# DLRM tower on one core: whole Gram blocks, moved ids loads, and an eleventh table selected by one-hot matmuls in three turns

### Which function is being tuned?

```python
e = jnp.stack([tbl_0[ids[:, 0]], tbl_1[ids[:, 1]], ..., tbl_25[ids[:, 25]]], axis=1)
combined = jnp.concatenate([dense[:, None, :], e], axis=1)            # 2048 x 27 x 128
inter = jnp.einsum('bfd,bgd->bfg', combined, combined)[:, iu, ju]     # 351 pairs, f < g
z = jnp.concatenate([dense, inter], axis=1)
h = jnp.concatenate([z, dense], axis=1)
h = jnp.maximum(h @ W_top1 + b_top1, 0.0)    # 607 x 512
h = jnp.maximum(h @ W_top2 + b_top2, 0.0)    # 512 x 256
y = h @ W_top3                               # 256 x 1
```

### Which lines change?

In turns 2 to 4 (of 0 to 7) the first table of 1250 rows is selected like the ten others, in ten pieces of 125 rows, and is not gathered; it is loaded and split at the end of turn 0. The one-hot ring has 12 pieces in place of 16. Gathered rows lie in seven buffers of one group each, in place of two buffers of one half. The Gram pieces of 64 matmuls become blocks of 128, and VectorE copies them at other places of its order. The ids of a turn come in parts of 2, 3, 3 and 2 or 3 tables in place of 3, 3, 3 and 1, and their loads stand elsewhere among the writes and reads of z. The ids of the gathers are loaded in two parts.

```diff
-RING = 16
+WITH_EXTRA = (2, 3, 4)
+ROWS = 7
+RING = 12
...
-    PARTS = [(k, min(k + IDS_PART, NS)) for k in range(0, NS, IDS_PART)]
+    PARTS = [(max(k - IDS_PART, 0), k) for k in range(2, NS + 2, IDS_PART)]
...
+    def tables_in(i):
+        return NS + int(i in WITH_EXTRA)
...
     def tables_of(h, g):
+        if g >= GROUPS - 1 and h // 2 in WITH_EXTRA:
+            return NG - GROUP, NG - 1
...
-        rows_sb = sb("rows_sb", [P, 2, NG, D])
+        rows_sb = sb("rows_sb", [P, ROWS, GROUP, D])
...
# SyncE, each turn
-                write_z(i - 1)
                 if i < LAST:
                     load_ids(i + 1, 0)
+                write_z(i - 1)
+                read_z(i - 1, runs[:len(runs) // 2])
+                if i < LAST:
                     load_ids(i + 1, 1)
-                read_z(i - 1)
+                read_z(i - 1, runs[len(runs) // 2:])
...
# GpSimd
-                    if h >= 2:
-                        gp.wait_ge(turned, (h - 2) * GROUPS + min(g, GROUPS - 1) + 1)
+                    if t >= ROWS:
+                        gp.wait_ge(turned, t - ROWS + 1)
...
# VectorE
+            def split_extra_lo():
+                dve.wait_ge(extra_hi, 1)
+                dve.tensor_tensor(table_parts(tab_lo, NS), extra_stage, table_parts(tab_hi, NS).bitcast(F32), ALU.subtract
+                                  ).then_inc(extra_lo, 1)
...
-                    make_onehot(i, 2)
                     copy_gram(2 * i - 2, 1)
                     place_x(i)
-                    for k in range(3, NS):
+                    make_onehot(i, 2)
+                    for k in range(3, tables_in(i)):
...
-                        if k == 5:
+                        if k == 4:
                             copy_gram(2 * i - 1, 0)
-                        if k == 8:
+                        if k == 6:
                             copy_gram(2 * i - 1, 1)
...
                 if i < LAST:
                     make_onehot(i + 1, 0)
+                if i == 0:
+                    split_extra_lo()
+                copy_gram(2 * i, 0)
+                if i < LAST:
                     make_onehot(i + 1, 1)
                 if i:
                     split_z(i - 1)
-                copy_gram(2 * i, 0)
...
# TensorE
-                for q in range(piece * PIECE, (piece + 1) * PIECE):
+                for q in range(HQ):
...
-                for k in range(1, NS):
+                for k in range(1, tables_in(i)):
                     if i and k == 1:
-                        grams(2 * i - 2, 1, 0)
+                        grams(2 * i - 2, 1)
                     select(i, k)
-                    if i and k == 1:
-                        grams(2 * i - 2, 1, 1)
...
                     if i and k == 3:
-                        grams(2 * i - 1, 0, 0)
+                        grams(2 * i - 1, 0)
                     if i >= 2 and k in (6, 7):
                         layer1(i - 2, k - 4)
+                    if i and k == 5:
+                        grams(2 * i - 1, 1)
                     if 5 <= k < 9:
                         turn_rows(2 * i, k - 5)
-                    if i and 4 <= k < 7:
-                        grams(2 * i - 1, (k - 3) // 2, (k - 3) % 2)
...
-                grams(2 * i, 0, 0)
                 turn_rows(2 * i + 1, 0)
                 if i >= 2:
                     layer2(i - 2, 1)
-                grams(2 * i, 0, 1)
+                grams(2 * i, 0)
                 turn_rows(2 * i + 1, 1)
...
-            grams(2 * LAST + 1, 0, 0)
-            grams(2 * LAST + 1, 0, 1)
-            grams(2 * LAST + 1, 1, 0)
-            grams(2 * LAST + 1, 1, 1)
+            grams(2 * LAST + 1, 0)
             layer1(LAST - 1, 3)
+            grams(2 * LAST + 1, 1)
             last_dense()
```

More of the change, by code:

```diff
@@ L23 @@
 UNIT = 512
-SCRATCH = 4096
+SCRATCH = 2048
 def feature_order(sizes):
     chosen = sorted(range(len(sizes)), key=lambda t: (sizes[t], t))[:SELECTED]
-    return [t for t in range(len(sizes)) if t not in chosen], chosen
+    extra = min((t for t in range(len(sizes)) if t not in chosen), key=lambda t: (sizes[t], t))
+    return [t for t in range(len(sizes)) if t not in chosen + [extra]] + [extra], chosen
 def pair_order(F):
@@ L59, in build_dlrm @@
     HQ = QUAD // 2
-    PIECE = HQ // 2
     ZC = -(-NPAIR // P)
@@ L64, in build_dlrm @@
     VP = 125
-    VC = [t.shape[0] // VP for t in selected_tables]
-    VAT = [sum(VC[:k]) for k in range(NS)]
+    tables = selected_tables + [gathered_tables[NG - 1]]
+    VC = [t.shape[0] // VP for t in tables]
+    VAT = [sum(VC[:k]) for k in range(NS + 1)]
     VT = sum(VC)
-    assert D == P and B == TURNS * COLS and NPAIR == ZC * ZP and all(t.shape[0] == VP * c and c % 2 == 0 for t, c in zip(selected_tables, VC))
-    SLOT = max(VC) * D
+    assert D == P and B == TURNS * COLS and NPAIR == ZC * ZP and all(t.shape[0] == VP * c and c % 2 == 0 for t, c in zip(tables, VC))
+    SLOT = max(VC[:NS]) * D
     STAGES = (P * F) // SLOT + 1
@@ L72, in build_dlrm, with column @@
     JOBS = NS + WEIGHTS
-    PARTS = [(k, min(k + IDS_PART, NS)) for k in range(0, NS, IDS_PART)]
+    PARTS = [(max(k - IDS_PART, 0), k) for k in range(2, NS + 2, IDS_PART)]
     NPART = len(PARTS)
     assert NPART == 4 and NG == GROUPS * GROUP and GROUPS == 4
+    def tables_in(i):
+        return NS + int(i in WITH_EXTRA)
+    SEL0 = [sum(tables_in(n) for n in range(i)) for i in range(TURNS + 1)]
+    def column(k):
+        return R + k if k < NS else R - 1
     def tables_of(h, g):
+        if g >= GROUPS - 1 and h // 2 in WITH_EXTRA:
+            return NG - GROUP, NG - 1
         if h == HALVES - 1 and g >= GROUPS - 1:
@@ L84, in groups, with gathers_by @@
         return GROUPS + 1 if h == HALVES - 1 else GROUPS
+    GROUP_SIZES = [tables_of(h, g)[1] - tables_of(h, g)[0] for h in range(HALVES) for g in range(groups(h))]
+    def gathers_by(t):
+        return sum(GROUP_SIZES[t % ROWS:t + 1:ROWS])
     runs, at = [], 0
@@ L92, in build_dlrm @@
     chunk_runs = [sum(r[2] == c for r in runs) for c in range(ZC)]
-    SIZES = [VC[k] // 2 for k in range(NS) for h in range(2)] * TURNS
+    SIZES = [VC[k] // 2 for i in range(TURNS) for k in range(tables_in(i)) for h in range(2)]
     ENDS = [sum(SIZES[:n + 1]) for n in range(len(SIZES))]
     def unit(i, k, h):
-        return (i * NS + k) * 2 + h
+        return (SEL0[i] + k) * 2 + h
     def units_to_free(n):
@@ L158, in build_dlrm @@
         small_in = sem("small_in")
-        idx_in = sem("idx_in")
+        idx_in = [sem(f"idx_in{s}") for s in range(2)]
         stage_in = [sem(f"stage_in{s}") for s in range(STAGES)]
@@ L173, in build_dlrm @@
         ids_in = [sem(f"ids_in{s}") for s in range(2)]
-        gathered = [[sem(f"gathered{a}_{g}") for g in range(GROUPS + a)] for a in range(2)]
+        gathered = [sem(f"gathered{s}") for s in range(ROWS)]
+        extra_in = sem("extra_in")
+        extra_hi = sem("extra_hi")
+        extra_lo = sem("extra_lo")
         onehot_ready = sem("onehot_ready")
@@ L212, in stage @@
             return xt[0:VP, SLOTS - 1, :, :].rearrange("d p f -> d (p f)")[:, s * SLOT:s * SLOT + n]
+        extra_stage = gram_sb[0:VP, 0:VC[NS] * D]
+        assert VC[NS] * D <= F * QT - P
         def weight_stage(s, n):
@@ L239, in load_ids @@
             def load_ids(i, n):
-                k0, k1 = PARTS[n]
+                k0, k1 = PARTS[n][0], min(PARTS[n][1], tables_in(i))
                 pi, pn = (i, n - 2) if n >= 2 else (i - 1, NPART - 2 + n)
-                sp.wait_ge(onehot_ready, unit(pi, PARTS[pn][1], 0))
+                if pi:
+                    sp.wait_ge(onehot_ready, unit(pi, min(PARTS[pn][1], tables_in(pi)), 0))
+                else:
+                    sp.wait_ge(onehot_ready, unit(0, (8, NS)[n], 0))
                 sp.dma_start(ids_sb[:, n % 2, 0:k1 - k0, :],
@@ L270, in write_z, with read_z @@
                 sp.dma_start(z_dram[:, :, :], gram_turn).then_inc(z_out, DMA)
-            def read_z(i):
+            def read_z(i, some):
                 sp.wait_ge(z_out, (i + 1) * DMA)
@@ L277, in read_z @@
                     sp.wait_ge(lo_ready, JOBS)
-                for e0, n, c, p0 in runs:
+                for e0, n, c, p0 in some:
                     sp.dma_start(z_sb[p0:p0 + n, c, :].rearrange("p (j q) -> p j q", j=NJ),
@@ L304, in store_y @@
                     sp.dma_start(out_last[i], rows).then_inc(y_out, DMA)
-            sp.dma_start(idx[:, :, :], idx_in_order).then_inc(idx_in, DMA)
+            sp.dma_start(idx[:, 0:2, :], idx_in_order[:, 0:2, :]).then_inc(idx_in[0], DMA)
             load_one(0)
@@ L312, in _ @@
                     load_one(k + 1)
+                if k == 3:
+                    sp.dma_start(idx[:, 2:HALVES, :], idx_in_order[:, 2:HALVES, :]).then_inc(idx_in[1], DMA)
                 if k == 7:
                     load_x(0)
+            extra = gathered_tables[NG - 1].rearrange("(p c) d -> p (c d)", c=VC[NS])
+            sp.wait_ge(lo_ready, STAGES * (NS // STAGES))
```

(94 more changed lines are left out.)

### What does the profiler show before the change?

How to read it: one execution, slowest core, us unless ns; L and a number is a source line. 1 busy time by engine, 2 the same in 40 slices (tenths; PEclk the granted TensorE clock), 3 DMA queues, 4 the chain that set the end, 5 groups by cost and what they waited for, 6 DMA issues and landing times.

```text
span 359.6 us, 14584 instructions
## 1 busy us (share of the span) xinstructions
PE 325.3 (90%) x6336; PEld 304.4 (85%) x6336; DVE 266.3 (74%) x783; ACT 176.4 (49%) x280; POOL 247.9 (69%) x264
## 2 busy tenths in 40 slices
PE   0866799987999999999999999999999999997696
PEld 0856688876999999998999999998999999997585
DVE  3999978995988669867888678876985789712331
ACT  2555546372425645465445653564447453464214
POOL 4777777777777777777777777777777777775000
PEclk9999999996999999999999999999999999998999
DMA  8999533465422833273334632283326532441230
GB/s 192 265 256 243 150 107 120 128 203 157 114 74 95 227 81 98 67 244 104 102 72 160 188 98 71 66 249 95 94 71 209 139 97 67 145 100 48 67 80 0
DMA packets 33741, 46.26 MB, mean 129 GB/s; under 512 B 20300, under 2 KB 23628, under 8 KB 33677
## 3 DMA queue, kind: packets, MB, share of 16 engines
q1 hardware_dynamic: 24420, 27.49, 26.6%
q0 software_dynamic: 8192, 16.79, 17.6%
q10 hardware_dynamic: 1065, 1.04, 0.9%
HBM read 38.21 MB, written 7.09 MB: 126 GB/s over the span
## 4 chain that ended last, share of the span: by engine, by line
PE 70%; DVE 17%; DMA 5%; issue 4%; SPq 2%; ACT 1%; DVEq 0%
PE select_ps L688 34%; DVE onehot L541 12%; PE gram_ps L717 12%; PE mlp_ps L732 8%; PE turn_ps L702 7%; PE mlp_ps L744 4%; PE mlp_ps L734 3%; DVE tab_lo L514 2%; DMA ids_sb<-in_ids_cols 2%; SPq L279 1%; DMA z_dram<-gram_sb 1%; DMA half_dram<-gram_sb 1%; DMA late<-z_dram 1%; PE gram_ps L832 1%; DVE gram_sb L553 1%
## 5 line engine op out<-in xcount | busy, mean ns | idle before, releaser
L366 POOL DMA_INDIRECT rows_sb<-in_tbl,idx x256 | 247.0, 965 | 81.3 <-issue 76.6
L541 DVE TENSOR_SCALAR onehot<-ids_sb,row_ids_f 125x256 fp32r<-125x256 int32 x640 | 199.8, 383 | 19.7 <-DMA ids_sb<-in_ids_cols 13.9
L688 PE MATMUL select_ps<-onehot,tab_hi 125*128 125x256 f32 x640 | 166.7, 297 | 20.7 <-DVE tab_lo L514 10.8
L688 PE MATMUL select_ps<-onehot,tab_lo 125*128 125x256 f32 x640 | 159.8, 286 | 0.0
L688 PEld LDWEIGHTS select_ps<-onehot,tab_hi 125*128 125x128 f32 x640 | 124.5, 194 | 26.5 <-issue 21.4
L688 PEld LDWEIGHTS select_ps<-onehot,tab_lo 125*128 125x128 f32 x640 | 124.8, 195 | 0.0
L404 ACT COPY xt<-turn_ps 128x512 f32<-128x512 f32 (+1 forms) x65 | 79.5, 1227 | 28.8 <-PE turn_ps L702 25.6
L393 ACT COPY xt<-select_ps 128x256 f32<-128x256 f32 x50 | 33.8, 695 | 55.5 <-PE select_ps L688 44.9
L717 PEld LDWEIGHTS gram_ps<-xt 128*27 128x27 f32 x4096 | 43.8, 105 | 19.5 <-issue 10.8
L717 PE MATMUL gram_ps<-xt 128*27 128x27 f32 x4096 | 52.6, 193 | 8.0 <-issue 4.2
L702 PE MATMUL turn_ps<-ident,rows_sb 128*128 128x128 f32 x256 | 40.7, 282 | 0.0
(11 more groups left out here) (81 smaller groups left out, 272.8 us busy)
## 6 DMA issues: line engine op xcount, KB each, us to landing
ids_sb<-in_ids_cols SPq DMA_DIRECT2D x21, 384.0 KB
z_dram<-gram_sb SPq DMA_DIRECT2D x7, 864.0 KB, 4.4
rows_sb<-in_tbl,idx POOLq DMA_INDIRECT x256, 2.5
xt<-in_tbl SPq DMA_DIRECT2D x7, 448.0 KB
late<-z_dram SPq DMA_DIRECT2D x84, 26.0 KB
ids_sb<-in_ids_cols SPq DMA_DIRECT2D x17, 128.0 KB, 7.7
x_sb<-in_dense_t SPq DMA_DIRECT2D x8, 128.0 KB
late<-in_w SPq DMA_DIRECT2D x4, 256.0 KB
```

Of the source, the lines that this page charges most:

```text
L366: gp.indirect_dma_start(out=rows_sb[:, h % 2, f, :], out_offset=None, in_=gathered_tables[f], in_offset=bass.IndirectOffsetOnAxis(ap=idx[: ...
L541: ins = dve.tensor_scalar(onehot[:, (c0 + c) % RING, :], ids_sb[0:VP, n % 2, k % IDS_PART, :], row_ids_f[:, int(k == NS - 1), r:r + 1], No ...
L688: mm = pe.matmul(select_ps[:, s % 2, 0:COLS], tab[:, VAT[k] + r, :], onehot[:, (c0 + c) % RING, :], start=(r == 0 and tab is tab_hi), stop ...
```

### How long did it take before?

| | before |
|---|---|
| median of 3 runs | 361.62 us (359.09 to 362.75) |
| profiled execution, its time and its span | 361.37 us, 359.6 us |
| TensorE (PE) busy | 325.3 us, 90% |
| TensorE weight loads (PEld) busy | 304.4 us, 85% |
| VectorE (DVE) busy | 266.3 us, 74% |
| ScalarE (ACT) busy | 176.4 us, 49% |
| GpSimd (POOL) busy | 247.9 us, 69% |
| mean granted TensorE clock | 0.986 of full speed |

### What was expected?

TensorE was taken to set the pace from about 95 to 320 us. The terms +5.9 - 5 - 2 + 4 - 1 + 2 made +4 us, so about 365.5 us, range 354 to 373.

### What happened to the run time?

The kernel now needs 2.8% more time.

The kernel after takes 371.19 us (median of 5 runs, 370.5 to 373.48) against 361.62 us (359.09 to 362.75, also of 5) before: ratio 1.0275, 95% interval 1.0233 to 1.0317. It is 9.6 us slower. The profiled execution took 371.19 us, its span is 369.4 us.

The account below looks back on a forecast made before the run.

Parts of the forecast that it names:

- Table and ring, +5.9 and nothing: Three turns: eleventh table's matmuls add 7.2 us, six transposes give back 1.3, net +5.9; smaller one-hot ring costs nothing.
- Gram blocks, -5 and +4: Whole Gram blocks on TensorE: fewer switches save 5 us, waits for instructions in the longer blocks cost 4 us.
- switches -5: TensorE between Gram pieces and selections: four switches fewer a turn, 0.19 us each, over seven turns, -5 us.
- waits +4: TensorE's issue waits in Gram blocks of 128 matmuls: 0.1 to 0.2 us a block, +4 us for 31.
- z in time for the last turn, -2: Last turn: earlier Gram copies should bring z in time, ending TensorE's 1.9 us wait for it, -2 us.
- The end, -1: End of the kernel: a layer now parts the Gram blocks that ran back to back, -1 us.
- The start, +2: Start, paced by VectorE: splitting the eleventh table and the wait for it add about 2 us.
- the ids at nothing: Moved ids loads: priced at nothing, because VectorE still has room, though less to run ahead with.

### Why was the prediction wrong?

The prediction was 365.5 us, a loss of 4 us; the kernel lost 9.6 us. Slower was the right side, and 371.2 us lies in the range, but 5.6 of the 9.6 us were not foreseen.

**The main cause of the loss is the eleventh table on a TensorE that has no idle time.** From 140 to 180 us of the kernel before TensorE was busy in 39.97 of 40 us, while the gathers that the table replaces kept it waiting in no place. With the table taken out and all else left, the kernel took 365.0 us in place of 371.2: 6.2 us of the 9.6. Of these some 3.6 us come only together with the smaller one-hot ring. The prediction had 5.9 us here; what it missed lies in the Gram blocks.

**Table and ring, +5.9 and nothing: a right sum by luck.** The prediction priced the table by its 60 matmuls, 7.2 us, less 6 transposes, 1.3 us, and put the smaller one-hot ring at nothing because VectorE was busy only 31 of 40 us. The row behind the transposes, 0.84 us for four, lay in a stretch with a granted clock of 0.77 (90 to 92 us). At a clock of 1.00 four take 0.44 us:

```profile
107.97 0.44 PE turn_ps L702 x4
```

So 0.7 us come back, and the net price would have been 6.5 us. The ring was not free either. With it back at 16 pieces (and five row buffers for seven) the kernel took 367.6 us, so 3.6 us hang on ring and table together; without the table the ring makes no difference (364.8 us with 16, 365.0 with 12). The eleventh table has units of five pieces, and in a ring of 12 the first five can be begun only when half of the table before them is used up. VectorE then needs 1.6 us, TensorE has 1 us of work left, and it stands 0.8 us. A mean busy share cannot show that. With the ring of 16 the table costs 2.8 us (367.6 against 364.8), less than its matmuls would give; why is not settled, but in the traces of these two runs the part behind turn 6 (from its layer 2 to the end) is 2.1 us shorter with the table.

**Gram blocks, -5 and +4: the step that failed is the allowance for waits inside a block.** The prediction took four switches fewer a turn at 0.19 us each and waits of 0.1 to 0.2 us a block. The switches are about right: in the traces of a turn four go, 0.7 us. The blocks lose more than allowed. Without the eleventh table the four blocks of a turn took 7.47 us where the eight pieces of the kernel before took 6.28 us, 0.30 us a block; with the blocks alone put into the kernel before, the same turn had 7.70 us, 0.36 us a block. For 31 blocks that is an estimate of 9 to 11 us in place of 4. That last kernel, with the earlier Gram copies and the layer between the last blocks, was measured 1.2 us slower than before (ratio 1.0032, 0.9997 to 1.0067), where the prediction's four terms for it (switches -5, waits +4, z -2, the end -1) make it 4 us faster: that is about 5 of the 5.6 us missed.

The allowance was read from a wait of 1.94 us (at 338.40 us) when "two pieces ran back to back". The program has four pieces there, and their work on both sides of the wait, 2.6 us, is that of four at 0.67 us:

```profile
336.47 1.93 PE gram_ps L717 x122
...
340.34 0.65 PE gram_ps L717 x44
```

The blocks of the turns lose their time otherwise, mostly in short waits named issue: the profile shows two of 0.09 us in a block of 1.93 us, and behind each the next matmul starts 0.28 us after the last one, where 0.01 us is the rule. The length alone is not what costs: three blocks late in the kernel after (at 334.60, 339.74 and 346.47 us) ran without such a wait in 1.20 to 1.27 us, no more than two pieces.

**z in time for the last turn, -2: failed.** The Gram copies do come earlier, but the change also puts VectorE's copy of the next Gram block ahead of its split of z. VectorE waits 5.8 us for that block, and only then splits a z that was there: from 332 to 336 us the DMA engines moved at most 1 GB/s. The waits of VectorE between 325 and 340 us in the kernel after, and its chain of waits:

```profile
DVE gram_sb L609 <- PE gram_ps L777: 5.8, 1, 5.8
```

```profile
334.60 1.23 PE gram_ps L777 x83
...
335.93 0.06 DVE gram_sb L609
...
336.45 0.56 DVE z_hi L645
...
337.03 0.97 DVE z_lo L647
...
338.05 1.34 PE mlp_ps L791 x9
```

TensorE still waits 1.3 us there, against 1.9 us before. With the blocks put alone into the kernel before, where VectorE still splits z first, the split began at 321.05 us and the layer at 327.03 us did not wait for it.

**The end, -1: right.** With a layer between the last two Gram blocks the wait of 1.94 us in issue shrank to 0.41 us:

```profile
347.74 1.26 PE mlp_ps L791 x9
...
349.55 0.41 issue
349.96 1.22 PE gram_ps L777 x79
```

All in all the part behind turn 6 became 1.9 us shorter. Of that 1.2 us are clock: the twelve matmuls of the layer behind the wait for z took 1.70 us in place of 2.91, at a granted clock of 1.00 in place of 0.53.

**The start, +2: of the right size, for another reason.** The prediction meant the splitting of the eleventh table. With the table neither loaded nor split, layer 2 of turn 2 begins at 123.88 us against 122.27 before; so those 1.6 us do not come from splitting it. With the table it begins at 125.82 us, and the 1.9 us more hold turn 2's own eleventh selection. These are single traces, and their clocks differ: from 84 to 92 us the granted clock was 0.57 before, 0.79 without the table and 1.00 in the kernel after.

**What stays open.** Without the table the kernel is 3.0 to 3.4 us slower than before. The blocks alone give 1.2 us of that and the ring nothing. The other 2 us lie among VectorE's new order, the ids loads and the row buffers, which were not tried one by one; the prediction put the ids at nothing and named no price for the others. The traces show where they arise. Without the table layer 2 of turn 2 begins at 123.88 us, with the blocks alone in the kernel before at 120.98 us; the next four turns take 159.8 and 159.4 us together, the rest 79.5 and 79.4 us. So the difference lies in the first turns, and the lower clock there (0.79 against 1.00 from 84 to 92 us) is part of it. That the new order can cost much is shown with old Gram pieces: under it, and without the table, the kernel took 372.6 us.

### What carries over to other kernels?

Moving work from an engine that keeps nobody waiting to the one that is busy without a gap costs time and gives none back, however long the first engine's queue looks: here 2.8 us with a ring that fits the new work and 6.2 us with one that does not. When a ring is made smaller, count it in the largest unit that will be written into it, and ask at that place how much work the reader still holds while the writer fills the unit; the busy share of the writer over a turn does not answer that. When a copy is moved earlier in the order of an engine, look at what now stands behind it. Before a row is used as a price, look at the granted clock of its stretch, and for a wait, at how much work ran before it.

### What did the runs show of the hardware?

The Gram matmuls (27 columns, four tiles of the array in turn) run at 0.67 us for 64 when alone, about 10 ns each. The blocks of 128 in the turns looked at here took 1.73 to 2.13 us, with short waits named issue inside; three blocks late in the kernel after took 1.20 to 1.27 us, with none. Longer waits of that kind also come and go with what lies around the blocks: 2.31 us at 82.8 us in the kernel before, 2.70 us at 83.8 us in the run without the eleventh table. What they are made of no run here shows. The Trainium skill, "Runtime: NRT & Kernel Launch", section "Instruction fetch mechanics", says that an engine's instructions are fetched in blocks of 256 (16 KiB) and that the cost of crossing from block to block is mostly hidden. The profile's instruction queue agrees on the size (50 packets, 0.82 MB, 16.4 KB each); whether these waits are such crossings is open.

Before, when TensorE had waited 1.9 us for z, nine matmuls took 2.27 us, and the granted clock from 326.4 to 330.0 us was 0.53; in the kernel after, behind a wait of 1.3 us, they took 1.34 us, and the granted clock was 1.00 from 338.0 to 369.4 us. Twice the 1.08 us of other places fits the lower of the clock's two levels, 1.2 in place of 2.4 GHz. The same fall stands behind the wait of 2.31 us at 82.8 us in the kernel before: from 86 to 90 us the granted clock was 0.50, and a selection of sixteen matmuls took 3.42 us in place of 1.92.
